# Quantizing activations two channel chunks at a time

### What does this kernel compute?

```python
def _L0_ffn_ref(x, weight):
    EPS = 1e-08
    w_scale = jnp.mean(jnp.abs(weight)) + EPS
    u = weight / w_scale
    w_quant = u + jax.lax.stop_gradient(jnp.clip(jnp.round(u), -1.0, 1.0) - u)
    a_scale = jnp.max(jnp.abs(x), axis=-1, keepdims=True) + EPS
    z = jnp.clip(x / a_scale * 127.0, -128.0, 127.0)
    a_quant = z + jax.lax.stop_gradient(jnp.round(z) - z)
    y = jnp.einsum('bsi,oi->bso', a_quant, w_quant)
    y = y * (w_scale * a_scale / 127.0)
    return y
...
x = x + _L0_attn_ref(_layernorm(x), ...)
x = x + _L0_ffn_ref(_layernorm(x), L0_ffn_weight)
x = x + _L1_attn_ref(_layernorm(x), ...)
x = x + _L1_ffn_ref(_layernorm(x), ...)
```

### Which lines change?

XN, U, R and B become twice as wide (1,024 columns). The loop goes over pairs of chunks: GpSimd still works on 512 columns at a time and fills both halves of XN, then each ScalarE and VectorE operation covers both. To make room, U and R move onto the place of WPB (weights used earlier in this part), and the writes that come first there wait for WPB's readers.

```diff
-        U_ = s.ov("U_", [128, QW], F32, 62 * 1024)
...
-        R_ = s.ov("R_", [128, QW], F32, 94 * 1024)
-        B_ = s.ov("B_", [128, QW], F32, 96 * 1024)
-        XN_ = s.ov("XN_", [128, QW], F32, 98 * 1024)
+        U_ = s.ov("U_", [128, 2 * QW], F32, 24 * 1024)
+        R_ = s.ov("R_", [128, 2 * QW], F32, 28 * 1024)
+        B_ = s.ov("B_", [128, 2 * QW], F32, 94 * 1024)
+        XN_ = s.ov("XN_", [128, 2 * QW], F32, 98 * 1024)
...
-            for c in range(NCH):
-                wx = ("XN00", "XN01", "XN02", "XN03") if qq == 0 and c == 0 \
+            for cp in range(0, NCH, 2):
+                wx = ("XN00", "XN01", "XN02", "XN03") if qq == 0 and cp == 0 \
                     else ()
-                s.xn_into(XN_[:], "XN", c, qq, eng="gpsimd", wx=wx)
-                s.do("gpsimd", lambda e, XN_=XN_, RAB=RAB:
-                     e.tensor_tensor(XN_[:], XN_[:], RAB[:], OP.mult),
-                     r=("XN", "RAB"), w=("XN",))
...
+                s.xn_into(XN_[:, 0:QW], "XN", cp, qq, eng="gpsimd", wx=wx)
+                s.xn_into(XN_[:, QW:2 * QW], "XN", cp + 1, qq, eng="gpsimd")
+                for j in range(2):
+                    s.do("gpsimd", lambda e, j=j, XN_=XN_, RAB=RAB:
+                         e.tensor_tensor(XN_[:, QW * j:QW * (j + 1)],
+                                         XN_[:, QW * j:QW * (j + 1)],
+                                         RAB[:], OP.mult),
+                         r=("XN", "RAB"), w=("XN",))
...
                 s.do("scalar", lambda e, R_=R_, U_=U_:
-                     e.activation(R_[:], U_[:], AF.Copy), r=("U",), w=("R",))
+                     e.activation(R_[:], U_[:], AF.Copy),
+                     r=("U",), w=("R",) + rwx)
...
-                s.do("vector", lambda e, c=c, U_=U_, R_=R_, AQW=AQW:
+                s.do("vector", lambda e, cp=cp, U_=U_, R_=R_, AQW=AQW:
                      e.scalar_tensor_tensor(
-                         AQW[:, QW * c:QW * (c + 1)],
+                         AQW[:, QW * cp:QW * (cp + 2)],
                          U_[:], -128.0, R_[:], OP.add, OP.subtract),
-                     r=("U", "R"), w=(f"AQc{c}",))
+                     r=("U", "R"), w=(f"AQc{cp}", f"AQc{cp + 1}"))
```

More of the change, by code:

```diff
@@ L817, in emit_l0f @@
                     xk = f"XN{grp}{ci}"
+                    xwx = ("WPB",) if grp == 1 and tt == 0 else ()
                     s.do(eng, lambda e, c=c, tt=tt, dst=dst, ci=ci:
@@ L822, in emit_l0f @@
                                          OP.subtract),
-                         r=(f"X{c}q{tt // 4}", f"MU{tt // 4}"), w=(xk,))
+                         r=(f"X{c}q{tt // 4}", f"MU{tt // 4}"), w=(xk,) + xwx)
                     s.do(eng, lambda e, tt=tt, dst=dst, ci=ci:
@@ L873, in emit_l0f @@
                  e.tensor_copy(RAB[:], s.PS[6][:]), r=("PS6",), w=("RAB",))
-            for c in range(NCH):
-                wx = ("XN00", "XN01", "XN02", "XN03") if qq == 0 and c == 0 \
+            for cp in range(0, NCH, 2):
+                wx = ("XN00", "XN01", "XN02", "XN03") if qq == 0 and cp == 0 \
                     else ()
-                s.xn_into(XN_[:], "XN", c, qq, eng="gpsimd", wx=wx)
-                s.do("gpsimd", lambda e, XN_=XN_, RAB=RAB:
-                     e.tensor_tensor(XN_[:], XN_[:], RAB[:], OP.mult),
-                     r=("XN", "RAB"), w=("XN",))
-                uwx = ("XN10", "XN11", "XN12", "XN13") if qq == 0 and c == 0 \
-                    else ()
+                s.xn_into(XN_[:, 0:QW], "XN", cp, qq, eng="gpsimd", wx=wx)
[6 more added lines that the diff above has]
+                         r=("XN", "RAB"), w=("XN",))
+                uwx = ("XN10", "XN11", "XN12", "XN13", "WPB") \
+                    if qq == 0 and cp == 0 else ()
                 s.do("scalar", lambda e, U_=U_, XN_=XN_:
@@ L886, in emit_l0f @@
                      r=("XN", "SM30"), w=("U",) + uwx)
+                rwx = ("WPB",) if qq == 0 and cp == 0 else ()
                 s.do("scalar", lambda e, R_=R_, U_=U_:
-                     e.activation(R_[:], U_[:], AF.Copy), r=("U",), w=("R",))
+                     e.activation(R_[:], U_[:], AF.Copy),
+                     r=("U",), w=("R",) + rwx)
                 for k in range(7, -1, -1):
```

### What did one profiled run look like?

How to read it: one execution, slowest core, us unless ns; L and a number is a source line. 1 busy time by engine, 2 the same in 40 slices (tenths; PEclk the granted TensorE clock), 3 DMA queues, 4 the chain that set the end, 5 groups by cost and what they waited for, 6 DMA issues and landing times.

```text
span 7702.8 us, 101841 instructions; the slowest of 8 cores (7690.6 to 7702.8 us)
## 1 busy us (share of the span) xinstructions
PE 5897.6 (77%) x15346; PEld 2150.6 (28%) x15346; DVE 2297.4 (30%) x3740; ACT 2055.5 (27%) x3076; POOL 614.4 (8%) x580
## 2 busy tenths in 40 slices
PE   6888988889853111769879988898778879779796
PEld 2333333333321000223222322322223323223232
DVE  1333213333105666121111111111133232342323
ACT  1333333333310000103223322232242241332420
POOL 0000000000002222000000000000021120210200
PEclk8888988889975555889889888998889989999896
DMA  1000000000011000000000000000022222222121
GB/s 54 1 1 1 1 1 1 1 1 1 3 45 41 1 0 0 17 1 1 1 7 1 1 1 1 1 1 1 6 61 71 70 61 77 61 67 75 58 75 66
DMA packets 58435, 179.42 MB, mean 23 GB/s; under 512 B 9723, under 2 KB 16294, under 8 KB 57894
## 3 DMA queue, kind: packets, MB, share of 16 engines
q1 hardware_dynamic: 57894, 172.92, 7.4%
HBM read 164.44 MB, written 8.39 MB: 22 GB/s over the span
## 4 chain that ended last, share of the span: by engine, by line
PE 68%; DVE 15%; issue 8%; ACT 4%; DMA 2%; POOL 1%; DVEq 1%; ACTq 0%; SPq 0%; POOLq 0%; PEldq 0%
PE PS L335 16%; PE PS L353 15%; PE PS L1301 11%; PE PS L1237 7%; DVE R__98 L895 3%; DVE W1L L1203 2%; PE PS L341 2%; DVE B__99 L892 2%; PE PS L360 2%; PE PS L279 1%; ACT W1H L1201 1%; PE PS L274 1%; PE PS L986 1%; PE PS L1001 1%; PE PS L946 1%
## 5 line engine op out<-in xcount | busy, mean ns | idle before, releaser
L347 ACT ACTIVATE E<-PS,SM 128x512 f32<-128x512 f32 x1280 | 864.2, 686 | 1364.8 <-PE PS L341 686.8
L364 DVE COPY RBF<-PS 64x512 f32<-64x512 f32 x128 | 88.2, 689 | 2258.1 <-PE PS L360 2217.2
L335 PE MATMUL PS<-QP,KHD 64*128 64x512 f32 x1280 | 747.4, 676 | 10.8 <-issue 10.7
L353 PE MATMUL PS<-E,VFB 128*128 128x512 f32 x1280 | 659.7, 611 | 4.9 <-ACT E L347 4.9
L353 PE MATMUL PS<-E,VFA 128*128 128x512 f32 x1280 | 658.4, 613 | 1.3 <-ACT E L347 1.3
L1237 PE MATMUL PS<-XNH,W1H 128*128 128x512 bf16 x1024 | 435.5, 425 | 184.4 <-ACT W1H L1201 145.6
L1237 PE MATMUL PS<-XNH,W1L 128*128 128x512 bf16 x1024 | 435.5, 425 | 122.6 <-DVE W1L L1203 108.4
L908 PE MATMUL PS<-AQW,WQB 128*128 128x512 bf16 x256 | 80.0, 454 | 500.6 <-DVE AQW L898 500.5
L1269 POOL TENSOR_TENSOR SC<-SC 128x512 f32<-128x512 f32 x128 | 161.6, 1263 | 3507.9 <-PE PS L1237 3485.5
L1237 PE MATMUL PS<-XNL,W1H 128*128 128x512 bf16 x1024 | 431.8, 422 | 0.3 <-DVE XNL L1185 0.2
L1301 PE MATMUL PS<-ACH,W1H 128*128 128x512 bf16 x1024 | 389.0, 380 | 33.8 <-ACT ACH L1280 33.6
(11 more groups left out here) (235 smaller groups left out, 6796.7 us busy)
## 6 DMA issues: line engine op xcount, KB each, us to landing
W1F<-w1p SPq DMA_DIRECT2D x128, 512.0 KB, 3.6
W2F<-w SPq DMA_DIRECT2D x128, 512.0 KB, 3.5
TM<-x_in SPq DMA_DIRECT2D x16, 512.0 KB, 12.1
WTR<-w0T SPq DMA_DIRECT2D x16, 512.0 KB, 3.6
y_out<-XO SPq DMA_DIRECT2D x16, 512.0 KB, 2.7
WPA<-wo1T SPq DMA_DIRECT2D x16, 256.0 KB, 2.5
WPA<-wuq SPq DMA_DIRECT2D x8, 128.0 KB, 2.1
WPB<-wuk SPq DMA_DIRECT2D x8, 128.0 KB, 2.1
```

Source lines behind the costliest of these rows:

```text
L335: e.matmul(s.PS[sb][:], k_lhsT(kc), q_rhs(qq), start=True, stop=not diag),
L347: e.activation(s.E32[eb][:], s.PS[sb][:], AF.Exp, bias=negc),
L353: e.matmul(pvbank[:], v_lhsT(kc), s.E32[eb][:], start=(kc == 0), stop=(kc == kcmax - 1)),
```

### How fast was the old version?

| | us |
|---|---|
| time, median of 3 runs | 7886.57 (7857.58 to 7978.64) |
| the profiled execution's own time | 7704.51 |
| its span on the slowest core | 7702.8 |
| PE busy | 5897.6 (77%) |
| DVE busy | 2297.4 (30%) |
| ACT busy | 2055.5 (27%) |
| POOL busy | 614.4 (8%) |
| granted TensorE clock, mean of the span | 0.85 |
| the same, 2520 to 2660 us | 0.52 |

### What was expected?

VectorE's serial chain was taken to bound the quantizing stage of about 600 us; 104 us saved over 16 pairs, against 17 us of lead-in and 2 us for TensorE, gave 85 us off: 7,800 us, range 7,755 to 7,850 us.

### Faster or slower?

Run time went down by 1.1%.

| | before | after |
|---|---|---|
| time, median of all executions, us | 7925.70 (10) | 7858.04 (9) |
| ratio of undisturbed executions | 1 | 0.9891 (0.9848 to 0.9933) |
| profiled span, slowest core, us | 7702.8 | 7615.0 |
| spans of all 8 cores, us | 7690.6 to 7702.8 | 7603.6 to 7615.0 |
| quantizing stage, 8 cores, us | 591.2 to 594.0 | 505.1 to 507.1 |

The kernel became 1.1% faster, with an interval from 0.7% to 1.5%. In most executions of both kernels some cores ran at a lower granted clock and took longer; the medians hold these executions, and the ratio compares only those without them, two of each kernel (7701.33 and 7702.52 us before, 7616.91 and 7618.96 us after).

What follows compares the result with a forecast made beforehand.

Steps and rivals of the forecast that it cites:

- fixed cost of 17 VectorE operations fewer a pair: Quantizer's VectorE chain: each merged pair of 512-wide operations saves 0.15 us, 17 x 0.15 us a pair of chunks.
- gaps between them: Quantizer's VectorE chain: about 0.11 us of gap goes with each merged bit operation, 16 x 0.11 us a pair of chunks.
- idle time ahead of the closing operation: Before the VectorE operation that writes the tile: one idle time of 1.07 us goes in each pair of chunks.
- ScalarE operations and handovers: Two ScalarE operations ahead of VectorE's: wider ones save some 0.6 us a pair, their handovers an estimated 0.5 us.
- VectorE slowed beside GpSimd: VectorE's loss while GpSimd prepares the next chunk: kept unchanged, as GpSimd's work is unchanged, unsure by some 15 us.
- GpSimd's lead-in of each quarter: First pair of each quarter waits for six GpSimd operations, not three: 3 x 1.38 us more, four times, 17 us.
- TensorE gets two tiles at once: TensorE, waiting for quantized tiles, gets the last two together: an estimated 2 us of cost.
- The strongest way to the other side: Each GpSimd operation holds up a wide VectorE operation for its whole length: about 80 us more, time near 7,880 us.

### Why was the prediction right, and where its parts were off?

The main cause: half as many VectorE operations over the same elements. With only the eight pairs of bit operations a pair of chunks put back to 512 columns, 72.6 of the 87.0 us that the stage had gained were lost again. With only the two ScalarE operations put back, 14.9 us were. These two sum to 87.5 us, so, if neither acts on the other, the rest of the change comes to about nothing: the longer start of each quarter, 13.8 us, eats what the shorter closing waits, 6.8 us, and the smaller overlap with GpSimd, 7.3 us, give.

The prediction had a net of 85 us off. The whole kernel moved by 87.8 us in the profiled spans, and the measured ratio of 0.9891 makes 7,800.6 us of the 7,886.57 us that the prediction started from. The median of all executions, 7,858.04 us, lies above its range of 7,755 to 7,850 us. The terms were not all right. This is the ledger, from both traces; the stage itself moved by 87.3 us:

| term | predicted, us | measured, us |
|---|---|---|
| fixed cost of 17 VectorE operations fewer a pair | -41 | -43.4 |
| gaps between them | -28 | -26.4 |
| idle time ahead of the closing operation | -17 | -6.8 |
| ScalarE operations and handovers | -18 | -16.1 |
| VectorE slowed beside GpSimd | 0 | -7.3 |
| GpSimd's lead-in of each quarter | +17 | +13.8 |
| TensorE gets two tiles at once | +2 | -1.3 |
| sum | -85 | -87.5 |

- **That the fixed cost per operation pays was right.** Undisturbed, the operations took 256 x (0.69 + 0.43) + 32 x 0.69 = 308.8 us before and 128 x (1.23 + 0.69) + 16 x 1.23 = 265.4 us after. The prediction gave every operation the saving of a subtraction, 0.15 us; the comparisons saved 2 x 0.43 - 0.69 = 0.17 us. The Trainium skill, "VectorE: DVE Perf Modes", on the TRN2 errata, says that VectorE operations from SBUF pay a fixed cost per instruction, and gives (N + 151)/0.96 ns for a float32 tensor_tensor. By that formula an estimate for 512 and 1,024 columns is 691 and 1,224 ns; this trace has 0.69 and 1.23 us.
- **The step that failed is the idle time ahead of the closing operation.** The prediction took one such wait of 1.07 us and let it vanish 16 times, 17 us. The wait was 1.07 us in the first quarter alone and 0.17 us in the other three; summed over all 32 chunks it had been only 13.1 us, and 6.3 us were left. So 6.8 us were saved. The row of that group in the kernel before held the sum, and a single instance from one quarter was multiplied instead.
- **The slowdown beside GpSimd was kept constant; it fell a little.** It is the busy time over the undisturbed one: 367.3 - 308.8 = 58.5 us before, 316.6 - 265.4 = 51.2 us after. Per chunk prepared beside VectorE that is 58.5/28 = 2.09 us and 51.2/24 = 2.13 us, so the price per chunk came out nearly the same, though its make-up differs: three delays of 0.37, 0.94 and 0.87 us a chunk before, five of 0.87 us a pair of chunks after. What fell is the number of such chunks: the second chunk of each quarter is now prepared before VectorE starts. With only the bit operations put back to 512 columns, the excess was 208.2 + 132.1 - 256 x 1.12 = 53.6 us, or 2.23 us for each of 24 chunks.
- **The strongest way to the other side did not come.** It had each GpSimd operation hold up a wide operation for its whole length, 1.38 us. With GpSimd's subtraction of every chunk issued twice, 24 of the added operations ran beside VectorE and its busy time rose by 20.8 us, 0.87 us each. The Trainium skill, "SBUF — State Buffer", on who interferes with whom, says that the port pair shared by VectorE and GpSimd is an exclusive lock held for a whole instruction and that the later one fully blocks. The trace agrees that both sides wait, GpSimd's 1.26 us becoming 2.06; but VectorE's added time of 0.87 us is below GpSimd's 1.26. One wide operation of the kernel after began while GpSimd's had 1.02 us of its 1.52 us left, and took 2.10 us instead of 1.23: what it lost is nearer to the rest of GpSimd's operation than to the whole.
- **The lead-in was the right cost, slightly too large.** From RAB to U took 5.83 us before and 9.95 after in the second quarter, 4.12 more. In the first it grew by only 1.47 us, because two of the three extra operations had run while the scale factors were still under way: 3 x 4.12 + 1.47 = 13.8 us. With half of the first pair prepared by VectorE, the stage fell by 10.1 us.
- **The ScalarE term was nearly right, but its parts had little behind them.** The prediction took 0.6 us a pair for the operations, from one length at each width, and 0.5 us for handovers, an estimate for which it named no row. Both ScalarE groups went from 23.1 + 20.2 to 18.4 + 16.9 us, 0.5 us a pair, and the other 8.1 us of the term, 0.5 us a pair, are handovers.
- **TensorE's two tiles at once cost nothing.** No row stood behind these 2 us either. From the end of a quarter's last closing operation to the next quarter's RAB copy, or to the stage's end, took 79.3 us in all four quarters before and 78.0 after. On core 1 of each kernel it was 79.6 and 79.4 us, so the 1.3 us are within what cores differ by.

So the outcome was met in part by luck, because the missed terms nearly cancelled: 10 us too much gain for the closing wait and 2 each for ScalarE and the gaps, against 7 us too little from the overlap with GpSimd, 3 each from the lead-in and TensorE, and 2 from the fixed costs.

### What carries over to other kernels?

In a chain of dependent elementwise operations, price the merge by the operation: two undisturbed lengths at the short width less one at the long, plus the gap between instructions, times the number of merged operations on the chain. Then look at what feeds the chain. A wider step also waits for a wider input at each start, and that part of the producer's work leaves the shadow. Take a wait's sum over its whole group as the term, not one instance of it multiplied.

### What did the runs show of the hardware that was not expected?

- A GpSimd tensor_tensor of 512 columns added 0.87 us to a VectorE bit operation of 1,024 columns (0.69 to 1.56, 1.23 to 2.10), and 0.37, 0.94 and 0.87 us in turn to three of 512 columns (0.43 to 0.80, 0.69 to 1.63, 0.43 to 1.30). With 24 more of them in the kernel with wide operations, VectorE's busy time rose by 20.8 us, again 0.87 each. GpSimd's own operations rose from 1.26 to as much as 2.06 us in the kernel after.
- The same closing operation waited 1.07 us in the first quarter and 0.17 us in the others, in both kernels (one wait in the kernel before took 0.54 us), with nothing recorded in that time. What does it was not tried; 3.6 us of the gain, four waits fewer by 0.90 us each, come from it.
